# Attention's row statistics, normalisations, router operations and scatters in other units of a fused transformer block

**Trace summary.** One profiled execution on the slowest core, in us unless ns is written; L12 is line 12 of the kernel. 1 busy time (PEld: TensorE's weight loads), 2 busy tenths in 40 slices (PEclk: granted clock), 3 DMA queues, 4 the chain that ended last, 5 costly groups with the idle time before them and its releaser, 6 DMA issues. The chain is left out here.

```text
span 1019.2 us, 18079 instructions
## 1 busy us (share of the span) xinstructions
PE 820.8 (81%) x6599; PEld 445.0 (44%) x6599; DVE 601.6 (59%) x1237; ACT 523.0 (51%) x841; POOL 489.3 (48%) x686
## 2 busy tenths in 40 slices
PE   8469999963878888988878888888888509999990
PEld 7437877841223223332323323333232307787780
DVE  7931121223788878887778888778774423234235
ACT  6323243342347766787566877566766303433330
POOL 6047456415755552665477432662125552545453
PEclk9769999996669999999799999999999758999995
DMA  7215576531454161531533415241202124423236
GB/s 201 81 27 151 146 195 171 150 113 40 148 139 137 31 193 34 167 89 30 174 86 96 138 31 158 79 113 56 58 8 89 48 66 149 136 78 101 74 138 232
DMA packets 96186, 110.81 MB, mean 109 GB/s; under 512 B 12280, under 2 KB 68764, under 8 KB 96105
## 3 DMA queue, kind: packets, MB, share of 16 engines
q1 hardware_dynamic: 84968, 89.25, 29.9%
q0 software_dynamic: 9216, 17.98, 6.8%
q10 hardware_dynamic: 1920, 2.51, 0.7%
HBM read 57.86 MB, written 52.89 MB: 109 GB/s over the span
## 5 line engine op out<-in xcount | busy, mean ns | idle before, releaser
L1907 DVE TENSOR_REDUCE m_blk<-banks 128x8 f32<-128x1024 f32 (+1 forms) x320 | 348.3, 1114 | 63.8 <-PE banks L1511 51.7
L1828 ACT ACTIVATE pt<-banks 128x1024 f32<-128x1024 f32 (+3 forms) x384 | 300.4, 811 | 136.5 <-PE banks L1495 134.2
L1543 PE MATMUL banks<-pt,vs 128*32 128x512 f32 (+3 forms) x1536 | 171.2, 519 | 7.2 <-POOL pt L2256 3.8
L1495 PE MATMUL banks<-qb,kp 64*128 64x512 bf16 (+3 forms) x768 | 129.1, 342 | 50.1 <-DVE m_blk L1907 46.2
L2256 POOL TENSOR_SCALAR_AFFINE_SELECT pt<-pt 128x512 f32<-128x512 f32 x128 | 81.5, 637 | 176.9 <-ACT pt L1828 176.6
L1511 PE MATMUL banks<-kp,qa 64*128 64x128 bf16 (+4 forms) x1152 | 123.3, 288 | 20.8 <-ACT pt L1828 11.7
L849 POOL DMA_INDIRECT xe<-xn_rows,slot_tok x80 | 79.9, 999 | 94.2 <-PE banks L1190 37.2
L675 POOL DMA_INDIRECT y_tab<-ys,ids x70 | 68.0, 972 | 81.3 <-DVE ys L635 64.2
L1106 ACT ACTIVATE he<-banks,b_up 128x512 f32<-128x512 f32 (+1 forms) x96 | 57.9, 616 | 90.0 <-PE banks L1190 89.6
L1511 PEld LDWEIGHTS banks<-kp,qa 48*128 48x128 bf16 (+1 forms) x1152 | 45.5, 97 | 127.6 <-ACT pt L1828 87.2
L585 ACT ACTIVATE hT<-banks,bfc 128x512 f32<-128x512 f32 (+1 forms) x96 | 56.2, 615 | 84.8 <-DVE bfc L607 48.8
(11 more groups left out here) (344 smaller groups left out, 1127.5 us busy)
## 6 DMA issues: line engine op xcount, KB each, us to landing
bucket<-zero SPq DMA_DIRECT2D x16, 660.0 KB, 5.6
qb<-q_stack SPq DMA_DIRECT2D x32, 192.0 KB, 3.5
qa<-q_stack SPq DMA_DIRECT2D x30, 192.0 KB, 3.6
kp<-k_stack SPq DMA_DIRECT2D x30, 192.0 KB, 4.2
q_stack<-qp SPq DMA_DIRECT2D x18, 256.0 KB
k_stack<-kq SPq DMA_DIRECT2D x18, 256.0 KB
y_slots<-ye SPq DMA_DIRECT2D x16, 256.0 KB, 2.5
mid<-x SPq DMA_DIRECT2D x8, 512.0 KB, 3.4
```

The costliest lines, as they stand in the source:

```text
L1495: i = nc.tensor.matmul(ring[SLOT["score", 2 * u + pair]][:, s, 0:w], kp[g][rows_s, pair, kb * P:(kb + 1) * P], qb[par][rows_s, pair, q0:q0 ...
L1543: i = nc.tensor.matmul(o_bank[VW * h:VW * h + VW, q:q + w], vs[par][:, kb, h, :], pt[u % PTS][:, h, 0:w], start=u in (0, SECOND), stop=u i ...
L1828: nc.scalar.activation(pt[u % PTS][:, 2 * pair:2 * pair + 2, 0:w], ring[SLOT["score", 2 * u + pair]][:, :, 0:w], ACT.Exp, scale=SCALE).the ...
L1907: nc.vector.tensor_reduce(dst, ring[slot][:, :, 0:blocks * P].rearrange("p s (j k) -> p s j k", k=P), AX.X, ALU.max).then_inc(m_done, 1)
```

**Starting point.**

- median of 3 runs: 1020.65 us (1020.26 to 1021.42)
- the profiled execution: 1020.99 us, span 1019.2 us
- busy: PE, DVE, ACT, POOL: 820.8, 601.6, 523.0, 489.3 us
- mean granted TensorE clock: 0.905
- reductions of maxima on DVE, 320: 348.3 us, 1114 ns each
- scatters on POOL, 48: 47.4 us, 987 ns each
- PE waiting for POOL's masks before values, 270 to 790 us: 3.8 us

**Task.**

```python
def _layernorm(x, axis=-1, eps=1e-05):
    m = jnp.mean(x, axis=axis, keepdims=True)
    v = jnp.var(x, axis=axis, keepdims=True)
    return (x - m) / jnp.sqrt(v + eps)
...
        scores = jnp.einsum('bhsd,bhtd->bhst', q, k) / scale
        if MASKED:
            causal = jnp.tril(jnp.ones((S, S), dtype=bool))
            scores = jnp.where(causal, scores, -jnp.inf)
        weights = jax.nn.softmax(scores, axis=-1)
        ctx = jnp.einsum('bhst,bhtd->bhsd', weights, v)
        ctx = ctx.transpose(0, 2, 1, 3).reshape(B, S, E)
        return ctx @ wo.T + bo
...
        logits = xt @ gate_w
        top_logits, top_idx = jax.lax.top_k(logits, k)
        ...
        exp_rank = jnp.cumsum(exp_mask.reshape(k * n, E), axis=0) - 1
        exp_rank = exp_rank.reshape(k, n, E)
        exp_mask = exp_mask * (exp_rank < cap).astype(jnp.int32)
...
    x = x + 0.5 * _L0_ffn_ref(_layernorm(x, axis=-1), L0_ffn_gate_w, L0_ffn_c_fc, L0_ffn_fc_bias, L0_ffn_c_proj, L0_ffn_proj_bias)
    x = x + _L0_attn_ref(_layernorm(x, axis=-1), L0_attn_wq, L0_attn_bq, L0_attn_wk, L0_attn_bk, L0_attn_wv, L0_attn_bv, L0_attn_wo, L0_attn_bo)
    x = x + 0.5 * _L0_ffn_ref(_layernorm(x, axis=-1), L0_ffn_gate_w, L0_ffn_c_fc, L0_ffn_fc_bias, L0_ffn_c_proj, L0_ffn_proj_bias)
```

**Change tried.** In each of the tables a pair (g, u) is a group and a unit, and the pair behind it is a range of the 8 token tiles. Attention's row statistics for the next batch go in front of single maxima of units 6 to 8 of g = 0; of the router's statistics two tiles and the moments go to g = 1. ScalarE's two normalisations are cut 3, 2 and 3 tiles over (0, 10), (0, 11), (1, 2) and (1, 10), (1, 11), (2, 2). The router's operations become generators, two steps of which run in front of each maximum; the wait for a step comes ahead of the next step. The scatters go from units 0 to 7 of g = 3 to units 3 to 10; in the last group their units stay.

```diff
+            def later(self, ins):
+
+                ins.then_inc(self.s, 1)
+                self.k += 1
+                yield
+                self.eng.wait_ge(self.s, self.base + self.k)
...
-        def router_top2(dve, lb, base, evac, evac_n):
-            step = Steps(dve, r_chain, base, ROUTER_STEPS - 2)
+        def router_choose(dve, lb, evac, evac_n, step):
+
             nc.vector.tensor_scalar(tok_id[:], tok_id[:], float(S), None, ALU.add)
             i = nc.vector.tensor_copy(lg[:].rearrange("p t e -> p (t e)"), lb[:, 0:T * E])
             i.then_inc(evac, 1)
+            yield
             dve.wait_ge(evac, evac_n)
-            step(nc.vector.tensor_reduce(top[:, :, 0], lg[:], AX.X, ALU.max))
-
...
-        def router_second(step):
-
...
-            step(nc.vector.scalar_tensor_tensor(lg2[:], hot[:, :, 0, :], NEG, lg[:], ALU.mult, ALU.add))
-            step(nc.vector.tensor_reduce(top[:, :, 1], lg2[:], AX.X, ALU.max))
-            one_hot(lg2, 1).then_inc(r_hot, 1)
-            nc.vector.tensor_tensor(gap[:], top[:, :, 1], top[:, :, 0], ALU.subtract).then_inc(r_hot, 1)
+                yield from step.later(nc.vector.tensor_reduce(top[:, :, k], l[:], AX.X, ALU.max))
+                yield from step.later(nc.vector.tensor_tensor(eq[:], l[:], wide, ALU.is_equal))
+                yield from step.later(nc.vector.tensor_tensor(cand[:], eq[:], place[:], ALU.mult))
+                yield from step.later(nc.vector.tensor_reduce(chosen[:, :, k], cand[:], AX.X, ALU.max))
+                i = nc.vector.tensor_tensor(hot[:, :, k, :], place[:], chosen[:, :, k:k + 1].broadcast_to([P, T, E]),
+                                            ALU.is_equal)
+                if k == 0:
+                    yield from step.later(i)
+                    yield from step.later(nc.vector.scalar_tensor_tensor(lg2[:], hot[:, :, 0, :], NEG, lg[:], ALU.mult,
+                                                                         ALU.add))
+                else:
+                    i.then_inc(r_hot, 1)
+                    nc.vector.tensor_tensor(gap[:], top[:, :, 1], top[:, :, 0], ALU.subtract).then_inc(r_hot, 1)
+            yield
 
...
-        def router_rank(rb, evac, step):
+        def router_rank(dve, rb, evac, call, buf, step):
             W = TOPK * E
             tk = taken[:].rearrange("p k e -> p (k e)")
-            step(nc.vector.tensor_tensor(ranks[:].rearrange("p t k e -> p t (k e)"),
-                                         rb[:, 0:T * W].rearrange("p (t w) -> p t w", w=W),
-                                         tk[:, None, :].broadcast_to([P, T, W]), ALU.add))
+            i = nc.vector.tensor_tensor(ranks[:].rearrange("p t k e -> p t (k e)"),
+                                        rb[:, 0:T * W].rearrange("p (t w) -> p t w", w=W),
+                                        tk[:, None, :].broadcast_to([P, T, W]), ALU.add).then_inc(step.s, 1)
+            step.k += 1
+            dve.wait_ge(step.s, step.base + step.k)
             nc.vector.tensor_tensor(tk, tk, rb[:, T * W:T * W + W], ALU.add).then_inc(evac, 1)
-            step(nc.vector.tensor_tensor(ranks[:], ranks[:], hot[:], ALU.mult))
-            step(nc.vector.tensor_reduce(rank[:], ranks[:], AX.X, ALU.add))
-
-        def router_rows(dve, call, buf, step):
-            router_places(step)
-            router_weights(dve, call, buf, step)
-
-        def router_places(step):
+            yield
+            yield from step.later(nc.vector.tensor_tensor(ranks[:], ranks[:], hot[:], ALU.mult))
+            yield from step.later(nc.vector.tensor_reduce(rank[:], ranks[:], AX.X, ALU.add))
             nc.vector.tensor_scalar(over[:], rank[:], float(CAP), SKIP, ALU.is_ge, ALU.mult)
-            step(nc.vector.tensor_tensor(place_in[:], rank[:], sign[:], ALU.mult))
-            step(nc.vector.scalar_tensor_tensor(place_in[:], chosen[:], -4.0 * CAP, place_in[:], ALU.mult, ALU.add))
-            step(nc.vector.tensor_tensor(place_in[:], place_in[:], over[:], ALU.add))
-
-        def router_weights(dve, call, buf, step):
+            yield from step.later(nc.vector.tensor_tensor(place_in[:], rank[:], sign[:], ALU.mult))
+            yield from step.later(nc.vector.scalar_tensor_tensor(place_in[:], chosen[:], -4.0 * CAP, place_in[:], ALU.mult,
+                                                                 ALU.add))
+            yield from step.later(nc.vector.tensor_tensor(place_in[:], place_in[:], over[:], ALU.add))
             dve.wait_ge(r_exp, call + 1)
-            step(nc.vector.tensor_scalar(es[:], eg[:], 1.0, None, ALU.add))
-            step(nc.vector.reciprocal(gap[:], es[:]))
+            yield from step.later(nc.vector.tensor_scalar(es[:], eg[:], 1.0, None, ALU.add))
+            yield from step.later(nc.vector.reciprocal(gap[:], es[:]))
             nc.vector.tensor_copy(rows[buf][:, :, C_P0], gap[:])
             nc.vector.tensor_tensor(rows[buf][:, :, C_P1], gap[:], eg[:], ALU.mult)
             nc.vector.tensor_tensor(row_ix[buf][:].rearrange("p k t -> p t k"), place_in[:], slot0[:],
                                     ALU.add).then_inc(r_idx, 1)
             step.end()
+            yield
...
+            NORM_AT = {(0, 10): (0, 3), (0, 11): (3, 5), (1, 2): (5, T)}
+            OUT_AT = {(1, 10): (0, 3), (1, 11): (3, 5), (2, 2): (5, T)}
+            SUMS_AT = {(6, 0): (0, 2), (6, 1): (2, HB), (7, 0): (HB, 6), (7, 1): (6, T)}
+            ROUTER_SUMS_AT = {(0, 9): (0, 2), (0, 10): (2, 4), (0, 11): (4, 6), (1, 3): (6, T)}
...
-                    act.wait_ge(n_rstd, b + 1)
+                    if t0 == 0:
+                        act.wait_ge(n_rstd, b + 1)
...
-                        if g == 0 and not bt.final and u >= 10:
-                            norm(b + 1, (u - 10) * T // 2, (u - 9) * T // 2)
-                        if g == 1 and not bt.first and 1 <= u <= 2:
-                            norm_out(b - 1, (u - 1) * T // 2, u * T // 2)
+                        if (g, u) in NORM_AT and not bt.final:
+                            norm(b + 1, *NORM_AT[g, u])
+                        if (g, u) in OUT_AT and not bt.first:
+                            norm_out(b - 1, *OUT_AT[g, u])
...
+
+                def moments_end(b):
                     dve.wait_ge(n_chain, 2 * b + 2)
                     nc.vector.tensor_scalar(n_negm[:], n_mv[:, :, 0], -1.0, None, ALU.mult)
                     nc.vector.tensor_scalar(n_var[:], n_mv[:, :, 1], EPS, None, ALU.add).then_inc(n_stat, 1)
...
-                        held["step"] = router_top2(dve, bank_of(at, name), call * ROUTER_STEPS + 2, c_evac, at[name] + 1)
+                        held["step"] = Steps(dve, r_chain, call * ROUTER_STEPS + 2, ROUTER_STEPS - 2)
+                        held["run"] = router_choose(dve, bank_of(at, name), c_evac, at[name] + 1, held["step"])
                     elif name == "r_rk":
                         dve.wait_ge(c_full, at[name] + 1)
-                        router_rank(bank_of(at, name), c_evac, held["step"])
+                        held["run"] = router_rank(dve, bank_of(at, name), c_evac, call, 0, held["step"])
...
                     for u in range(NU):
+                        if g == 2 and not bt.first and u == 6:
+                            out_task(at, "r_lg", b - 1)
+                        if g == 2 and not bt.first and u == 10:
+                            out_task(at, "r_rk", b - 1)
                         for m in range(M_FROM[u], M_FROM[u + 1]) if more else ():
+                            if not bt.first and ((g == 2 and 6 <= u <= 10) or (g == 3 and u == 2)):
+                                for _ in range(2):
+                                    next(held["run"], None)
+                            if g == 0 and not bt.final and (u, m - M_FROM[u]) in SUMS_AT:
+                                sums(b + 1, *SUMS_AT[u, m - M_FROM[u]])
+                            if g == 0 and not bt.final and u == 8:
+                                (moments, moments_end)[m - M_FROM[u]](b + 1)
                             reduce(n + 1, m, SLOT["max", m])
                         if u == 2 and ("ctx0", g - 1) in at:
                             context(at[("ctx0", g - 1)], n - 1, (g - 1) % NG, 1)
                         if g == 0 and not bt.first and 5 <= u <= 6:
                             out_task(at, ("o_p0", "o_p1")[u - 5], b - 1)
-                        if g == 0 and not bt.final and u in (5, 7):
-                            sums(b + 1, {5: 0, 7: HB}[u], {5: HB, 7: T}[u])
-                        if g == 0 and not bt.first and u >= NU - T // 2:
-                            t = 2 * (u - (NU - T // 2))
-                            if t == 0:
+                        if (g, u) in ROUTER_SUMS_AT and not bt.first:
+                            t0, t1 = ROUTER_SUMS_AT[g, u]
+                            if t0 == 0:
                                 dve.wait_ge(c_evac, at["o_p1"] + 1)
-                            router_sums(x2, t, t + 2)
```

(52 more changed lines are left out.)

**Effect.** The kernel now needs 1.2% less time.

The changed kernel took 1007.79 us (median of 4 runs, 1006.41 to 1009.92) against 1020.45 us; the ratio is 0.9877, with a 95% interval of 0.9846 to 0.9908. Run again later beside 29 runs of the kernel before, it took 1010.32 us (median of 6) against 1020.33 us, ratio 0.9901 (0.9867 to 0.9935). It is faster by 10 to 12.5 us. A ratio leaves out single runs that lie more than 1.5% above the fastest of the same kernel (one of 25 runs of the kernel before, one of the twelve with only the router's steps, three of the twelve with the scatters put back), while a median counts all of them.

A forecast was written before the change was run, and what follows sets the result against it. It took TensorE in attention to be held up by VectorE's unreduced bank pairs. Group gains of 0.7, 1.0 and 0.3 us less 0.3 gave 1.7 us a batch, 5.1 us over three: 1015.5 us expected, between 1009.5 and 1020.5.

The forecast's parts named there:

- the first group of a batch, where VectorE is nearly full, gains 0.7 us: Attention, g = 0: about 1.9 us of VectorE's router statistics and moments move out to g = 1, gaining 0.7 us.
- three batches gain and all else stays: Whole kernel: 1.7 us for each of three batches with router work, 5.1 us in all; prologue, tail and experts unchanged.
- the third group gains 1.0 us from splitting the router's bursts: Attention, g = 2: breaking up the router's bursts ahead of maxima gains 1.0 of its 5.1 us over g = 3.
- the fourth group gains 0.3 us: Attention, g = 3: six scatters instead of twelve in masked units may shrink TensorE's 3.8 us mask waits; gain 0.3 us.
- the second group gives back 0.3 us: Attention, g = 1: it takes over router statistics and moments, about 1.9 us of VectorE, and loses 0.3 us.
- VectorE idles 6.7 us in the third group: Attention, g = 2: idle times added from the timeline give VectorE about 6.7 us, read as room for work.
- the wait for reductions, 46.2 us over attention: Attention: bank pairs VectorE has not yet reduced hold TensorE up before scores, 46.2 us.
- the way to the slower side: g = 1 and g = 2, unit 2: transposes wait about 1 us six times, clock fall spreads: 1023 us; slower 0.12.

**Why the prediction was right or wrong.**

The direction was right; the time was below the forecast range, 1007.8 us against 1015.5 (1009.5 to 1020.5). The second measurement, 1010.3 us, lies just inside the range.

The largest part of the gain that the runs can place is the seam between the first and second head group of a batch, and the clock behind it. There ScalarE ran four normalisation tiles (1.64 us) ahead of an exponential, and VectorE statistics and moments ahead of a context and of maxima. In the second batch TensorE paused four times for 0.3 to 0.9 us and was then granted 0.63 of its clock over 4.6 us; with the work cut and moved the pauses ahead of the same work were 0.23 to 0.36 us and the clock stayed full. In the second and third batch the clock fell in 10 of 10 such seams with either piece or both in the old place and in 1 of 10 with both moved. With the statistics and normalisations moved and nothing else, the kernel took 1015.3 us, a ratio of 0.995 (0.9922 to 0.9978), about 5 us faster, about half of the gain or less.

From the whole change, taking back the statistics with the router's normalisation left a ratio of 0.9961 instead of 0.9877 to 0.9901, and taking back ScalarE's normalisation of the next batch left 0.9949. Each alone loses at least half of the gain, because a burst of either engine is enough to stop TensorE at this seam for about a microsecond: 0.98 us for VectorE's context in the one trace, 1.19 us for an exponential in the other. Their intervals (0.9924 to 0.9998 and 0.9913 to 0.9985) lie clear of that of the change's first measurement (0.9846 to 0.9908) and overlap a little with that of its second (0.9867 to 0.9935); the lengths of the first group bear them out, 33.5 and 34.7 us with the one back and 33.0 and 32.7 us with the other, where it went from 33.4 to 31.3 us with the change.

The pause is not the whole cause of the fall. In the first batch a wait of 1.18 us at the same place left the clock at full, and with the work cut and moved the same short pauses were followed by a fall in one trace and not in another. What else sets it off is open.

- Step: the first group of a batch, where VectorE is nearly full, gains 0.7 us. The direction was right, the size three times too small and the mechanism half of it. It measured 2.1 to 2.2 us. The term counted only VectorE's load. It left out ScalarE's burst at the same place and the fall of the granted clock behind the pauses; two batches of one run with the same code, one with a fall and one without, took 32.57 and 31.14 us, so about 1.4 us of the term is clock. This is the step that failed first of all, as the largest error of the sum: the three batches with router work give 6.4 us instead of 2.1.
- Step: three batches gain and all else stays. The first batch got no term, though ScalarE's normalisation is cut there too. Its seam took 7.6 us in all four traces with four tiles in a row and 6.6 us in all six with the tiles cut, 1.0 us that the sum put at nothing; here it is the pause alone, as the clock did not fall.
- Step: the third group gains 1.0 us from splitting the router's bursts. The traces have 2.0 us a group on average (34.9 to 32.8 us), but with only this part in the kernel the time was 1019.7 us, ratio 0.9978 (0.9948 to 1.0008). So 2.2 us in all, against 3.0 forecast, and not told from none; its own trace has 103.5 us in the three groups, as the kernel before. With the bursts put back into the changed kernel it took 1010.0 us (four runs, ratio 0.983 to 0.9954), and no loss can be told. The first pair of traces showed 4.8 us in the second batch and misleads: the changed kernel's run lacked the stretch at half clock (about 3 to 14 us long) that nine of ten traces have there, and the changed kernel traced again took 34.25 us, not 30.77.
- Step: the fourth group gains 0.3 us, since fewer scatters stand among the masks. Wrong in sign, and counted for three batches where the scatters move in two. With only the scatters moved the kernel took 1024.1 us, ratio 1.005 (1.0021 to 1.008). The masks were relieved (TensorE's wait for them fell from 3.8 to 0.9 us), but twelve scatters in a row now delay GpSimd's splitting of the maxima, for which TensorE waits 1.9 us, and the clock falls there: in 11 of 12 such groups, against 3 of 8 with the scatters in their old units. The prediction looked at one wait for GpSimd and not at what else stands in its program order. In the whole change the loss did not show in the time: with the scatters back in it the ratio was 0.9905, against 0.9901.
- Step: the second group gives back 0.3 us. In two batches it gave back nothing (32.5 us both ways); in the last, which has no next batch to project, it went from 28.8 to 32.1 us, with about 3 to 14 us at half clock. There the router's moments (0.63 us and two operations of 0.17 us) now stand between maxima, TensorE's waits for reductions grow from 0.21, 0.43 and 0.49 us to 0.44, 0.52 and 0.89 us, and the clock falls behind them in all six traces with the moments there and in none of the four without. Taken over three batches that is 3.2 us lost, against 0.9 forecast.
- Step: VectorE idles 6.7 us in the third group, so there is room. The sum of the idle times is right, the reading is not: its two longest waits, 2.03 and 1.61 us, lay in a stretch where TensorE was busy throughout and granted 0.50 of its clock. That was TensorE being slow and no free room at full speed.
- Step: the wait for reductions, 46.2 us over attention, is what holds TensorE up. It fell by 5 to 6 us with the whole change, but also to 38.7 us with the statistics and the router's normalisation put back, where most of the gain was gone, and it stayed at 45.2 us with the scatters put back, where all of it was there. Its total does not tell the time.
- Step: the way to the slower side, transposes that wait for the last normalisation tiles. It did not come: no such wait stands among TensorE's long ones in the changed kernel.

With the sizes of the traces the sum of the groups is 8.2 us: 6.4 and 1.0 gained in the first groups, 6.0 in the third, 2.0 lost in the fourth and 3.2 in the second. The times have 10.1 to 12.5 us, and where the rest lies is open.

The parts measured alone, -5.1 and -2.2 us, and the scatters +5.1, do not add up to the -10.1 to -12.5 us of the whole. The changed kernel with the scatters alone put back gave 0.9905, 9.7 us by the ratio (6.0 to 13.4), and the 7.3 us of the first two parts is within that. Whether the parts help each other beyond their sum is left open; so is why the scatters cost 5 us alone and nothing in the whole.

**What to carry to other kernels.**

Where TensorE shares a few PSUM banks with two readers, look for the places where both have side work ahead of the next read, and cut that work into shorter pieces over more of the reads; here either one left in its place kept TensorE waiting 0.9 to 1.2 us at a time and the clock falling in 10 of 10 seams. A total of waits over a long stretch can shrink while the time does not. When an operation is moved on an in-order engine, list what stands behind it there up to the next consumer of TensorE's, not only what it was in front of. And where the clock falls in one run and not in another of the same code, compare the same stretch in several traces before a difference of one pair is believed.

**What the runs showed of the hardware.**

- A single pause of TensorE of 1.19 us at the end of a first head group was followed by a fall from 2.4 to 1.2 GHz for about 3 us in batch 1, the second one, and by none in batch 0, the first one, of the same trace; such a fall cost 1.4 us of a 31 us group. Pauses of 0.23, 0.29 and 0.36 us were followed by a fall in one trace and by none in another.
- The clock also fell, in nine of ten traces, at the opening of the third group of batch 1, behind the router's f32 transposes and around its small f32 matmuls (sixteen passes, 2.36 us), although TensorE was shown busy at least 0.7 of every microsecond in the 8 us ahead of it. There it lasted about 3 to 14 us; at about 10 us it cost 3.5 us.
- One and the same kernel, the changed one with its scatters put back, ran from 1000.65 to 1019.94 us. What decides the spread is open; the mean granted clock does not order the times (1009.82 us at 0.894, 1013.42 us at 0.912).
- GpSimd's scatters took 0.97 us each and 1.27 us from start to start; twelve in a row kept it from other work for 15.1 us.
